# The last attention layer of a four-layer kernel, scheduled as slots of one head group each

## The diff under test

The four engines' bodies for a batch become one straight list of slots, -13 to 67, without a hardware loop. Slot i belongs to head group i (group g of batch b, i = 4b + g). In it PE transposes the probabilities of group i, makes the scores of group i + 2 and multiplies the values of group i - 1. The rest of a batch is dealt over its four slots: half of the q and k projection of batch b + 3 in each of slots g = 0 and 1, the output transpose of b - 1 in g = 1, the q head rows of b + 2 and the final product of b - 1 in g = 2, the k head rows of b + 2 and the v projection of b + 3 in g = 3. Both kinds of head rows now use bank 3, one after the other, so the k rows wait for the q low parts. The output transpose and the final product move from bank 7 to bank 0, which they share with the v projection. The normed input, q and k parts get two buffers each, the value parts three. The old bodies that are taken out are shown above, not in this diff.

```diff
-S3_BANK = (4, 5, 3, 4)
-HEAD_ROW_BANK = (5, 3)
+L3_SLOTS = range(-13, UNITS + 4)
+S3_BANK = (4, 5)
...
-        xn = sb("xn", [128, KC, T])
+        xn = sb("xn", [128, 2, KC, T])
...
-        v3_parts = sb("v3_parts", [128, 2, 2, HEADS, V3], FP16)
+        v3_parts = sb("v3_parts", [128, 3, 2, HEADS, V3], FP16)
         q3_hi_part = sb("q3_hi_part", [128, GROUPS, T], FP16)
-        q3_stack = sb("q3_stack", [128, GROUPS, T], FP16)
-        k3_parts = sb("k3_parts", [128, 2, GROUPS, T], FP16)
+        q3_stack = k_rows[:, 0:4].rearrange("p (s c) n -> p s (c n)", s=2).rearrange("p s (g t) -> p s g t", t=T)
+        k3_parts = qk_rows[:].rearrange("p (s c) w n -> p s c (w n)", s=2).rearrange("p s c (g t) -> p s c g t", t=T)
...
+                def l3_project(w, b):
+
+                    if w == 0:
+                        pe.wait_ge(xn_ready, b + 1)
+                        at_least(pe, qk_g_ready, b)
                     for k in range(KC):
...
+                        i = mm(bank[1][:, w * N:(w + 1) * N], xn[:, b % 2, k], w_qkv_sb[:, k, w * N:(w + 1) * N], start=(w == 0 and k == 0), stop=(k == KC - 1), skip_group_check=True)
+                    if w == 1:
+                        i.then_inc(qkv3_ready, 1)
 
                 def l3_project_v(b):
+
+                    at_least(pe, out_ready, b - 3)
                     at_least(pe, v3_copied, b)
                     for k in range(KC):
...
+                        i = mm(bank[0][:, 0:N], xn[:, b % 2, k], w_qkv_sb[:, k, 2 * N:], start=(k == 0), stop=(k == KC - 1), skip_group_check=True)
                     i.then_inc(v3_projected, 1)
...
+                def l3_head_rows(w, b):
+                    if w == 0:
+                        pe.wait_ge(qk3_ready, b + 1)
+                        at_least(pe, k3_copied, b)
+                    else:
+                        pe.wait_ge(q3_copied, b + 1)
+                    for g in range(GROUPS):
+                        i = nc.tensor.transpose(bank[3][:, g * T:(g + 1) * T], qk_pad[:, w, 4 * g:4 * g + 4].rearrange("p h d -> p (h d)"), identity[:])
+                    i.then_inc(head_rows_transposed, 1)
+
+                def l3_scores(n):
+                    b, g = divmod(n, GROUPS)
+                    if g == 0:
+                        pe.wait_ge(k3_copied, b + 1)
+                    at_least(pe, probs3_ready, n - 1)
                     rows = slice(32 * g, 32 * g + 32)
                     for j in range(4):
                         for part in range(2):
...
+                            i = mm(bank[S3_BANK[g % 2]][:, j * T:(j + 1) * T], q3_stack[rows, b % 2, j], k3_parts[rows, b % 2, part, j], start=(j == 0 and part == 0), stop=(part == 1), skip_group_check=True)
                     i.then_inc(scores3_ready, 1)
...
+                    at_least(pe, probs3_t_lo_ready, n - 1)
...
-                        at_least(pe, out_ready, b)
+                        at_least(pe, o_ready, b)
...
                 def l3_output_rows(b):
                     pe.wait_ge(o_ready, b + 1)
+                    pe.wait_ge(v3_copied, min(b + 4, B))
                     for k in range(KC):
-                        i = nc.tensor.transpose(bank[7][:, k * 128:(k + 1) * 128], o_sb[:, k * 128:(k + 1) * 128], identity[:])
+                        i = nc.tensor.transpose(bank[0][:, k * 128:(k + 1) * 128], o_sb[:, k * 128:(k + 1) * 128], identity[:])
...
+                for i in L3_SLOTS:
+                    b, g = divmod(i, GROUPS)
+                    if is_unit(i):
+                        l3_transposes(i)
+                    if is_unit(i + 2):
+                        l3_scores(i + 2)
+                    if is_unit(i - 1):
+                        l3_values(i - 1)
+                    if g < 2 and is_batch(b + 3):
+                        l3_project(g, b + 3)
+                    if g == 1 and is_batch(b - 1):
                         l3_output_rows(b - 1)
...
+                    if g >= 2 and is_batch(b + 2):
+                        l3_head_rows(g - 2, b + 2)
+                    if g == 2 and is_batch(b - 1):
                         l3_final(b - 1)
...
+                    if g == 3 and is_batch(b + 3):
+                        l3_project_v(b + 3)
...
+                for i in L3_SLOTS:
+                    b, g = divmod(i, GROUPS)
+                    if is_unit(i):
+                        l3_prob_highs(i)
+                    if is_unit(i + 1):
+                        l3_exponentials(i + 1)
+                    if g == 0 and is_batch(b + 1):
+                        l3_key_highs(b + 1)
+                    if g == 0 and is_batch(b + 2):
+                        l3_value_highs(b + 2)
+                    if g == 1 and is_batch(b + 3):
+                        l3_squares(b + 3)
+                    if g == 2 and is_batch(b - 1):
                         l3_output_copy(b - 1)
...
+                    if g == 2 and is_batch(b + 2):
+                        l3_query_highs(b + 2)
+                    if g == 3 and is_batch(b + 4):
+                        l3_norm(b + 4)
...
+                for b in range(-3, B):
+                    if is_batch(b):
+                        l3_take_x3(b)
+                    if is_batch(b + 3):
+                        l3_head_norms(b + 3)
...
+                for i in L3_SLOTS:
+                    b, g = divmod(i, GROUPS)
+                    if is_unit(i + 2):
+                        l3_maxima(i + 2)
+                    if g == 0 and is_batch(b - 1):
                         l3_row_sums(b - 1)
...
+                    if g == 3 and is_batch(b - 1):
+                        l3_out(b - 1)
+                    if is_unit(i):
+                        l3_prob_lows(i)
+                    if g == 0 and is_batch(b - 1):
                         l3_outputs(b - 1)
...
+                    if g == 0 and is_batch(b + 1):
+                        l3_key_lows(b + 1)
+                    if g == 1 and is_batch(b + 2):
+                        l3_value_lows(b + 2)
+                        l3_head_scale(b + 2)
+                    if g == 2 and is_batch(b + 3):
+                        l3_head_means(b + 3)
+                        l3_head_gain(b + 3)
+                    if g == 3 and is_batch(b + 2):
+                        l3_query_lows(b + 2)
```

More of the change, by code:

```diff
@@ L327, in at_least @@
                 engine.wait_ge(semaphore, value)
[L329 to L336, removed]
         def is_batch(b):
-            return not isinstance(b, int) or 0 <= b < B
+            return 0 <= b < B
         def unit_group(u):
@@ L624, in _ @@
                 pe.wait_ge(xg_ready, 1)
-                def l3_project_qk(b):
-                    pe.wait_ge(xn_ready, b + 1)
-                    at_least(pe, qk_g_ready, b)
+                def l3_project(w, b):
+                    if w == 0:
+                        pe.wait_ge(xn_ready, b + 1)
+                        at_least(pe, qk_g_ready, b)
                     for k in range(KC):
-                        i = mm(bank[1][:], xn[:, k], w_qkv_sb[:, k, 0:2 * N], start=(k == 0), stop=(k == KC - 1), skip_group_check=True)
-                    i.then_inc(qkv3_ready, 1)
+                        i = mm(bank[1][:, w * N:(w + 1) * N], xn[:, b % 2, k], w_qkv_sb[:, k, w * N:(w + 1) * N], start=(w == 0 and k == 0), stop=(k == KC - 1), skip_group_check=True)
+                    if w == 1:
+                        i.then_inc(qkv3_ready, 1)
@@ L633, in l3_project_v @@
                 def l3_project_v(b):
+                    at_least(pe, out_ready, b - 3)
                     at_least(pe, v3_copied, b)
                     for k in range(KC):
-                        i = mm(bank[0][:, 0:N], xn[:, k], w_qkv_sb[:, k, 2 * N:], start=(k == 0), stop=(k == KC - 1), skip_group_check=True)
+                        i = mm(bank[0][:, 0:N], xn[:, b % 2, k], w_qkv_sb[:, k, 2 * N:], start=(k == 0), stop=(k == KC - 1), skip_group_check=True)
                     i.then_inc(v3_projected, 1)
[L639 to L645, removed]
@@ L652, in l3_scores, with l3_transposes @@
                         for part in range(2):
-                            i = mm(bank[S3_BANK[g]][:, j * T:(j + 1) * T], q3_stack[rows, j], k3_parts[rows, part, j], start=(j == 0 and part == 0), stop=(part == 1), skip_group_check=True)
+                            i = mm(bank[S3_BANK[g % 2]][:, j * T:(j + 1) * T], q3_stack[rows, b % 2, j], k3_parts[rows, b % 2, part, j], start=(j == 0 and part == 0), stop=(part == 1), skip_group_check=True)
                     i.then_inc(scores3_ready, 1)
-                def l3_transposes(b, g):
-                    pe.wait_ge(probs3_ready, b * GROUPS + g + 1)
-                    at_least(pe, probs3_t_lo_ready, b * GROUPS + g - 1)
+                def l3_transposes(n):
+                    g = n % GROUPS
+                    pe.wait_ge(probs3_ready, n + 1)
+                    at_least(pe, probs3_t_lo_ready, n - 1)
                     for j in range(4):
@@ L661, in l3_transposes, with l3_values @@
```

(132 more changed lines are left out.)

34 lines of the change are left out of this document (1 added, 33 removed).

## The program it belongs to

```python
def _L3_cond_ref(x, emb, W_emb, b_emb, g_norm, W_qkv, g_q, g_k, W_out):
    ...
    scale, shift = jnp.split(scale_shift, 2, axis=-1)
    xn = _rms_norm(x, g_norm) * (1.0 + scale) + shift
    qkv = xn @ W_qkv
    ...
    q = _rms_norm(q, g_q)
    k = _rms_norm(k, g_k)
    logits = jnp.einsum('bhqd,bhkd->bhqk', q, k) * d ** (-0.5)
    attn = jax.nn.softmax(logits, axis=-1)
    o = jnp.einsum('bhqk,bhkd->bhqd', attn, v)
    o = jnp.swapaxes(o, 1, 2).reshape(b, n, dim)
    return o + o @ W_out
...
x = x + _L3_cond_ref(x, cond_2048[:, None, :], ...)
```

## The kernel as it stood

| | before |
|---|---|
| median of 3 runs | 1322.82 us (1317.32 to 1336.23) |
| the profiled execution, its own time | 1319.99 us |
| span of its profile | 1318.1 us |
| PE busy | 1021.1 us (77%) |
| VectorE (DVE) busy | 1029.3 us (78%) |
| ScalarE (ACT) busy | 852.4 us (65%) |
| GpSimd (POOL) busy | 544.9 us (41%) |
| last attention, first norm to end of span | 1070.02 to 1318.1 us |

### One profiled run, no edit

How to read it: one execution, slowest core, us unless ns; L and a number is a source line. 1 busy time by engine, 2 the same in 40 slices (tenths; PEclk the granted TensorE clock), 3 DMA queues, 4 the chain that set the end, 5 groups by cost and what they waited for, 6 DMA issues and landing times.

```text
span 1318.1 us, 57446 instructions
## 1 busy us (share of the span) xinstructions
PE 1021.1 (77%) x19697; PEld 769.1 (58%) x19697; DVE 1029.3 (78%) x5528; ACT 852.4 (65%) x4511; POOL 544.9 (41%) x1488
## 2 busy tenths in 40 slices
PE   2888888888967777777777777777777769888987
PEld 1444444433456666666666666666666646766666
DVE  0788888883279999999999999999999537776774
ACT  1688888872256766666666666666666417776674
POOL 2456666652034443444444444434444234443440
PEclk9999999995955555555555555555555567887786
DMA  8000000000000000000000000000000000000000
GB/s 312 11 1 2 2 2 2 2 2 0 0 3 0 0 0 0 0 0 0 0 0 0 0 0 0 0 0 0 0 0 0 1 0 5 12 8 8 8 12 13
DMA packets 10854, 13.48 MB, mean 10 GB/s; under 512 B 6036, under 2 KB 8728, under 8 KB 10648
## 3 DMA queue, kind: packets, MB, share of 16 engines
q1 hardware_dynamic: 10792, 12.67, 2.8%
HBM read 10.57 MB, written 2.10 MB: 10 GB/s over the span
## 4 chain that ended last, share of the span: by engine, by line
DVE 43%; PE 31%; ACT 14%; issue 9%; POOL 1%; DMA 1%; DVEq 1%; SPq 1%; ACTq 0%; POOLq 0%
DVE bank L1208 7%; DVE stage_base L1208 6%; DVE linear L1208 6%; DVE cubic L1208 6%; PE bank L462 5%; PE bank L630 4%; PE bank L526 3%; ACT q_squared L816 3%; DVE tanh_lo L1237 3%; DVE negmax L1152 3%; PE bank L660 3%; ACT tanh_hi L814 3%; DVE h_tile L1208 2%; ACT probs_t L745 2%; PE bank L441 2%
## 5 line engine op out<-in xcount | busy, mean ns | idle before, releaser
L543 PE MATMUL bank<-tanh_hi,coupling_parts 128*128 128x16 f16 x6144 | 248.4, 175 | 146.1 <-ACT tanh_hi L814 146.1
L543 PEld LDWEIGHTS bank<-tanh_hi,coupling_parts 128*128 128x128 bf16 x6144 | 204.1, 105 | 172.6 <-ACT tanh_hi L814 172.4
L557 PE MATMUL bank<-h_split,w_hh_parts 128*128 128x16 f16 x4608 | 205.4, 175 | 37.5 <-POOL h_split L1038 37.4
L1152 DVE TENSOR_REDUCE negmax<-bank 128x2 f32<-128x512 f32 x256 | 170.3, 688 | 58.9 <-PE bank L441 58.2
L557 PEld LDWEIGHTS bank<-h_split,w_hh_parts 128*128 128x128 bf16 x4608 | 175.9, 104 | 49.8 <-POOL h_split L1038 46.2
L814 ACT ACTIVATE tanh_hi<-bank 128x32 f16<-128x32 f32 x512 | 98.2, 192 | 147.4 <-DVE bank L1208 147.4
L745 ACT ACTIVATE probs_t<-bank 128x512 f32<-128x512 f32 x256 | 149.0, 601 | 17.0 <-PE bank L446 16.1
L559 PE MATMUL bank<-h_split,w_hh 128*128 128x16 f16 x1536 | 154.1, 174 | 0.0
L1108 POOL TENSOR_TENSOR qk_rstd<-qk_mean,minus_half 128x32 f32<-128x32 f32 x16 | 86.9, 5429 | 129.4 <-DVE qk_mean L1366 129.4
L549 PE MATMUL bank<-tanh_lo,coupling 128*128 128x16 f16 x2048 | 135.2, 177 | 0.0
L1208 DVE SCALAR_TENSOR_TENSOR bank<-bank,stage_base 128x32 f32<-128x32 f32 x512 | 102.3, 200 | 35.4 <-PE bank L549 11.0
(11 more groups left out here) (167 smaller groups left out, 2759.0 us busy)
## 6 DMA issues: line engine op xcount, KB each, us to landing
mask_rows<-in_cond_rows_dram SPq DMA_DIRECT2D x4, 512.0 KB, 8.0
SEQ<-in_x_seq_dram SPq DMA_DIRECT2D x1, 2048.0 KB, 15.3
out_dram<-v_batch SPq DMA_DIRECT2D x16, 128.0 KB, 1.7
GI<-in_x_cbn_dram SPq DMA_DIRECT2D x3, 512.0 KB, 8.1
w_hh_sb<-in_w_hh_dram SPq DMA_DIRECT2D x1, 768.0 KB
w_ih_sb<-in_w_ih_dram SPq DMA_DIRECT2D x1, 768.0 KB
w_qkv_sb<-in_w_qkv_dram SPq DMA_DIRECT2D x1, 768.0 KB
GI<-in_x_cbn_dram SPq DMA_DIRECT2D x2, 256.0 KB, 4.3
```

The lines of the kernel that those rows point to most:

```text
L543: mm(bank[s % 2][:, m * B:(m + 1) * B], coupling_parts[:, part, k, m * 128:(m + 1) * 128], tanh_hi[:, s % 2, k * B:(k + 1) * B], start=(pa ...
L557: mm(dst, w_hh_parts[:, part, k, columns], h_split[:, k, 0], start=(first and k == 0 and part == 0), stop=False, skip_group_check=True)
L1152: nc.vector.tensor_reduce(negmax0[:, u % 2, :, j], bank[i % 3][:].rearrange("p (c k) -> p c k", c=KC), AXIS_X, ALU.max, negate=True).then_ ...
```

## On the chip

The kernel now needs 3.2% more time.

The changed kernel takes 1368.32 us, the median of 4 runs (1362.49 to 1377.97), against 1326.38 us for the kernel before with one more run counted (1317.32 to 1336.23). The ratio is 1.0322, 95% interval 1.0223 to 1.0421: slower, by 42 us. The profiled execution is the slowest of the four, 1377.97 us with a span of 1376.1 us. Of the 58 us between the two spans, 10 lie ahead of the last attention, where nothing was changed: its first norm starts at 1080.39 us instead of 1070.02, and in the first attention the clock was granted at 0.76 between 50 and 100 us, where the profile before has 1.00.

The account below looks back on a forecast made before the run. The prediction took PE to carry the chain in the last attention, 248 us of the span. It summed 1322.8 + 23 (net waits) + 3 (start) - 8 (overlap) to about 1340 us, range 1305 to 1367.

Parts of the forecast that it names:

- removes no work: Last attention: the change leaves the work as it was; only PE's waits were summed, with nothing for dearer pieces.
- The wait of the k head rows: Slot g = 3: PE waits for the q low parts, last in VectorE's slot; 2.1 us idle a batch.
- Two smaller new waits: Slot g = 2: q rows wait for the head scale, the final product for the output copy; 0.9 us a batch.
- The waits taken out: PE waits before two value products and the output transpose, 0.60 + 0.32 + 0.54 us, nearly go: -22 us over 15 batches.
- The clock should still fall once a batch; I count no gain from it: Last attention's batches: idle time is again in one piece, so PE's clock still falls once a batch; no gain counted.
- The start: Start of the last attention: single-file head rows and batch 1's power ending before the second scores cost about 3 us more.
- The 8 us that overlap would give back: Last attention: waits shorter where the engines overlap better than counted; perhaps 8 us back.
- The way to the other side: Last attention: spread idle time keeps 2.4 GHz, new wait under 1 us; about 1297 us; faster by over 2% given 0.12.

## Afterwards

### Why the prediction had the direction and missed the size

The prediction was 1340 us with a range up to 1367; the kernel takes 1368. In the two profiles the last attention takes 48 us more, 2.7 us in each steady batch (17.05 instead of 14.33 us). The main cause of the loss is one wait that the change adds. In the slots g = 3 the k head rows need the bank of the q head rows, so PE stands until VectorE has subtracted the q low parts, which were put last in VectorE's slot, behind the maxima that need the same slot's scores. With that one subtraction moved to the front of its slot the kernel took 1312.95 us, 55 us less and 0.8% less than the kernel before the change (ratio 0.9922, 0.9883 to 0.9961). The prediction had this wait. The step that failed is that the change "removes no work", taken to mean that PE's own pieces cost what they did: this term was put at nothing and measured about 15 us.

The steps, one by one. Waits and pieces are counted from start to next start here, at full clock, in the two kernels whose waits were filled with transposes of the identity that nobody uses.

- **The wait of the k head rows was put at 2.1 us a batch: right.** The profile shows 1.82 us of idle time (29.2 us over 16 batches), 1.96 us from start to start. It comes from following the slot's order of both engines by durations.
- **Two smaller new waits were put at 0.9 us together: right in the sum, in part by luck.** Measured are 0.35 + 0.55 us of idle time, 1.2 us from start to start. The final product does wait for the output copy, as said (0.55 us). The q head rows, said to wait for the head scale, do not; the other 0.35 us is the output transpose waiting for the value low parts, which the prediction does not name.
- **The waits taken out were put at 1.5 us a batch: a little low.** The profile's idle time counts from the modelled end of a piece, and that end lies about 0.15 us behind the point where the next piece can start (a value piece is shown 0.55 us long, its successor starts 0.40 us after it). From start to start the old waits held 1.9 us and the new ones hold 3.2 us. Net that is 1.3 us a batch, where the prediction had 1.5.
- **"The change removes no work", so that only waits were summed: this is the step that failed.** The instructions are the same, their time on PE is not. A batch's four scores take 2.19 us in the slots against 1.58 us before (three of them, 24 matmuls in a row, took 1.03 us; one alone takes 0.55 us). The transposes of the probabilities take 2.13 against 1.84 us, the head rows in halves 0.98 against 0.87 us, the q and k projection in halves 1.90 against 1.82 us, and the rest nearly cancels. That is about 1.0 us a batch, 15 us of the 48. For the scores it is shown by a run: with the three scores of the kernel before only parted by other PE work, the same instructions in all, its batch at full clock grew by 0.6 us, from 12.19 and 12.49 to 12.84 and 13.11 us. For the other pieces it is read from the timelines alone.
- **"The clock should still fall once a batch; I count no gain from it": right in kind, and no loss was counted either.** With the wait left in place but filled by 16 unused transposes, the steady batches ran at full clock and took 14.53 us instead of 17.05: the falls cost the changed kernel 2.5 us a batch. With the kernel before's own waits filled in the same way its batch took 12.26 us instead of 14.33: 2.1 us. The falls became dearer by between 0.4 and 0.5 us a batch, 7 us in all. As an estimate, the Trainium skill, "TensorE: Matmul & The Clock Gate", section Terms, puts the penalty at the throttled time x (1 - K/N), half of it at half rate. A mean clock of 0.82 over batches of 17.05 us is 6.1 us at 1.2 GHz, so 3.1 us, and 0.84 over 14.33 us is 4.6 us, so 2.3 us. The runs bear out the order of size; what they paid is a little less.
- **The start was put at 3 us: too small.** From the first norm to the first division by row sums it takes 42.4 us instead of 30.8; the last three batches give 5 us back (they are 9.7 us shorter than three steady ones, where before they were 4.9 us shorter). Net 7 us. That a batch now goes through four slots with three batches in flight is the likely reason; no run tried it.
- **The 8 us that overlap would give back did not come.** Nothing in the trace answers to them.

Over 15 batches that is 19 us of waits (predicted 23), 15 us of dearer pieces (0) and 7 us of clock (0), with 7 us at the start (3) and none given back by overlap (8 less): 48 us, as the profiled pair shows, where the prediction summed to 18. What the moved subtraction takes away is 1.6 us of wait and 2.5 us of clock a batch. So the dealing into slots, without the wait, has a batch of 12.95 us, faster than the 14.33 us before only because its clock holds: at full clock the kernel before has 12.26 us, and filled in that way it took 1292.19 us in all, less than any other kernel here.

The way to the other side that the prediction named, the clock held at 2.4 GHz by evenly spread idle time and the new wait under 1 us, for 1297 us, is what the moved subtraction brought about, at 1313 us.

### What to carry to other kernels

When two engines each have a fixed order in a slot, look for an item that one engine needs from the other in the same slot, and put it ahead of everything that needs something back: here one subtraction of 0.68 us at the end of the list instead of the front cost 55 us. Price a stretch of short PE waits by what the clock does behind it, which can be more than the wait itself (2.5 us against 1.6 us here), and test it by filling the wait with unused matmuls. And take PE's time for a piece from start to next start in the surroundings that it will have: dealt out as single pieces, the same matmuls took 1.0 us a batch longer.

### What the runs showed of the hardware that was not expected

- More work on PE made both kernels faster: 1368.32 to 1335.98 us and 1322.43 to 1292.19 us, by unused transposes in waits. The Trainium skill, "TensorE: Matmul & The Clock Gate", section "Part 1: The HAM clock gate", says that the default state is throttled and activity releases the throttle. These two runs agree: the mean clock in the steady batches went from 0.82 to 1.00 and from 0.84 to 0.99.
- PE's busy time in the profile did not tell where the clock falls. With the subtraction moved to the front the clock stayed at 1.00 over 155 us with PE 142.35 us busy (92%). In the kernel before with filled waits and its three first scores parted by unused transposes it fell in every second batch, with PE busy 152.29 of 153.39 us.
- The 24 score matmuls of three groups in a row took 1.03 us, 43 ns each, where 8 by themselves take 0.55 us, 69 ns each, at the same full clock. The operands of the three groups lie in different partitions (32 each); whether that or the lack of other work between them makes the difference, no run separates.
